# Context products of the second layer on quarters of the matrix array, with the probabilities turned in the bank of their scores

## The diff under test

The block diagonal goes. The transposes of a pair write into the bank that held its scores, and one scalar copy of 128 by 256 takes them into `turned_probs`. `PV` is made of 16 products of 64 keys by 64 value columns by 64 queries; the value half (`half`) chooses the half of the output partitions, the sequence of the two (`b`) chooses the half of the input rows and one of two banks, `PT` and `C`, now one tensor `PT_C`. Within a bank the two token tiles are interleaved (`(q t)`), and the output product reads its weights from `ctxT` with a stride of two elements. The scores of pair g + 2 wait for the copy of the turned probabilities of pair g.

```diff
@@ -293,7 +293,7 @@
         v += [sb(f"v_{n}", [P, NT, 2 * HD1]) for n in range(KV_EARLY, KV_SLOTS)]
-        blocks = [sb(f"blocks_{n}", [P, 2, NT, P]) for n in range(2)]
+        turned_probs = [sb(f"turned_probs_{n}", [P, T]) for n in range(2)]
@@ -303,7 +303,8 @@
         S = [bank(f"S_{n}") for n in range(2)]
-        PT, C, acc = bank("PT"), bank("C"), bank("acc")
+        PT_C = ctx.enter_context(nc.psum_tensor("PT_C", [P, 2, BANK], F32))
+        PT, C, acc = PT_C[:, 0, :], PT_C[:, 1, :], bank("acc")
@@ -315,7 +316,7 @@
         set_up_by_pool = signal("set_up_by_pool", named("POOL", "bv", "mask", "bias_keys"))
-        zeros = signal("zeros", ["v0", "early keys", "late keys", "blocks"])
+        zeros = signal("zeros", ["v0", "early keys", "late keys"])
         unit_hi = signal("unit_hi", [st[1:] for st in named("ACT", "hi")])
@@ -409,6 +410,22 @@
+        def context(b, odd, t):
+            return PT_C[:, b, odd * P:(odd + 1) * P].rearrange("p (q t) -> p t q", t=NT)[:, t, :]
+        def of_head(odd):
+            return PT_C[:, :, odd * P:(odd + 1) * P]
+        def by_row_half(tile, odd):
+            return tile[:, odd, :].rearrange("p (b n) -> p b n", b=2)
+        def tokens_of(tile, odd, t):
+            return tile[:, odd, :].rearrange("p (n t) -> p t n", t=NT)[:, t, :]
         def by_head(ap):
@@ -517,9 +534,6 @@
                     pool.memset(kT_late[:, :, :, :, SEQ], 0.0).then_inc(zeros.sem, 1)
-                    for n in range(2):
-                        last = pool.memset(blocks[n][:, :, :, :], 0.0)
-                    last.then_inc(zeros.sem, 1)
@@ -600,18 +614,12 @@
                     act.wait_ge(T_full.sem, T_full.after(st))
-                    if g == 0:
-                        act.wait_ge(zeros.sem, zeros.after("blocks"))
-                    pt = PT[:, 0:T].rearrange("p (t e q) -> p t e q", e=2, q=SEQ)
-                    for b in range(2):
-                        part = slice(b * SEQ, (b + 1) * SEQ)
-                        last = act.activation(blocks[g % 2][part, :, :, part].rearrange("p e t q -> p t e q"), pt[part, :, :, :], ACT.Copy)
-                    last.then_inc(T_taken.sem, 1)
+                    act.activation(turned_probs[g % 2][:, :], s_bank(("S", g))[:, 0:T], ACT.Copy).then_inc(T_taken.sem, 1)
                 elif kind == "PV":
                     for odd in range(2):
-                        act.activation(ctxT[g % CTX_SLOTS][0][:, odd, :], C[:, odd * T:(odd + 1) * T], ACT.Identity,
+                        act.activation(by_row_half(ctxT[g % CTX_SLOTS][0], odd), of_head(odd), ACT.Identity,
                                        bias=col("xv1", 2 * g + odd)).then_inc(ctx_hi.sem, 1)
@@ -790,8 +798,8 @@
                         dve.wait_ge(ctx_hi.sem, ctx_hi.after(st + (1,)))
-                        dve.scalar_tensor_tensor(ctxT[g % CTX_SLOTS][1][:, odd, :], C[:, odd * T:(odd + 1) * T], col("xv1", 2 * g + odd),
-                                                 ctxT[g % CTX_SLOTS][0][:, odd, :].bitcast(F32), ALU.add, ALU.subtract).then_inc(ctx_lo.sem, 1)
+                        dve.scalar_tensor_tensor(by_row_half(ctxT[g % CTX_SLOTS][1], odd), of_head(odd), col("xv1", 2 * g + odd),
+                                                 by_row_half(ctxT[g % CTX_SLOTS][0], odd).bitcast(F32), ALU.add, ALU.subtract).then_inc(ctx_lo.sem, 1)
                 elif kind == "up":
@@ -1012,7 +1020,7 @@
                     if before[0] == "S":
-                        pe.wait_ge(probs_done.sem, probs_done.after(("N", before[1])))
+                        pe.wait_ge(T_taken.sem, T_taken.after(("T", before[1])))
                     else:
@@ -1026,11 +1034,9 @@
                     pe.wait_ge(probs_done.sem, probs_done.after(("N", g)))
-                    if g >= 1:
-                        pe.wait_ge(T_taken.sem, T_taken.after(("T", g - 1)))
                     for t in range(NT):
                         first = t * P
-                        last = pe.transpose(PT[:, first:first + P], probs[g % 2][:, t * P:(t + 1) * P], const("ident"))
+                        last = pe.transpose(s_bank(("S", g))[:, first:first + P], probs[g % 2][:, t * P:(t + 1) * P], const("ident"))
                     last.then_inc(T_full.sem, 1)
@@ -1040,9 +1046,13 @@
                         for t in range(NT):
-                            first = odd * T + t * P
-                            last = pe.matmul(C[:, first:first + P], v[g % KV_SLOTS][:, t, odd * HD1:(odd + 1) * HD1], blocks[g % 2][:, odd, t, :],
-                                             start=True, stop=True)
+                            for half in range(2):
+                                for b in range(2):
+                                    keys = slice(b * SEQ, (b + 1) * SEQ)
+                                    own, of = slice(half * SEQ, (half + 1) * SEQ), odd * HD1 + half * SEQ
+                                    last = pe.matmul(context(b, odd, t)[own, :], v[g % KV_SLOTS][keys, t, of:of + SEQ],
+                                                     turned_probs[g % 2][keys, t * P + odd * SEQ:t * P + (odd + 1) * SEQ], start=True, stop=True)
                     last.then_inc(C_full.sem, 1)
@@ -1054,7 +1064,7 @@
                     w = unit(("qo", g))
-                    three_halves(pe, acc_half(a, t), lambda h, odd: ctxT[g % CTX_SLOTS][h][:, odd, t * P:(t + 1) * P],
+                    three_halves(pe, acc_half(a, t), lambda h, odd: tokens_of(ctxT[g % CTX_SLOTS][h], odd, t),
                                  lambda h, odd: w[h][:, UNIT // 2 + odd * D:UNIT // 2 + (odd + 1) * D], range(2),
```

## The program it belongs to

```python
def _cross_attention(q_in, kv_in, wq, bq, wk, bk, wv, bv, wo, bo, bias_k, bias_v):
    b, q_len, _ = q_in.shape
    t = kv_in.shape[1]
    qh = (q_in @ wq + bq).reshape(b, q_len, H, K)          # H = 16, K = 128, q_len = t = 64
    kh = (kv_in @ wk + bk).reshape(b, t, H, K)
    vh = (kv_in @ wv + bv).reshape(b, t, H, K)
    kh = jnp.concatenate([kh, jnp.broadcast_to(bias_k, (b, 1, H, K))], axis=1)
    vh = jnp.concatenate([vh, jnp.broadcast_to(bias_v, (b, 1, H, K))], axis=1)
    logits = jnp.einsum('bqhk,bthk->bhqt', qh, kh) / sqrt(K)
    weights = jax.nn.softmax(logits, axis=-1)
    ctx = jnp.einsum('bhqt,bthk->bqhk', weights, vh).reshape(b, q_len, H * K)
    return ctx @ wo + bo
```

## The kernel as it stood

| | |
|---|---|
| time, median of 3 runs | 211.91 us (211.19 to 212.36) |
| profiled execution, its own time | 211.76 us |
| its span, slowest core (all cores) | 209.6 us (207.1 to 209.6) |
| matrix engine (PE) busy | 197.3 us, 94%, 1702 products |
| vector engine (DVE) busy | 140.0 us, 67% |
| scalar engine (ACT) busy | 133.6 us, 64% |
| GpSimd (POOL) busy | 105.2 us, 50% |
| chain that ended last, PE's share | 80% of the span, of it L1044 7%, L1023 4%, L1033 2% |
| granted clock of PE, by core | 0.983 to 1.000 |

### Its profile

How to read it: one execution, slowest core, us unless ns; L and a number is a source line. 1 busy time by engine, 2 the same in 40 slices (tenths; PEclk the granted TensorE clock), 3 DMA queues, 4 the chain that set the end, 5 groups by cost and what they waited for, 6 DMA issues and landing times.

```text
span 209.6 us, 4364 instructions; the slowest of 8 cores (207.1 to 209.6 us)
## 1 busy us (share of the span) xinstructions
PE 197.3 (94%) x1702; PEld 186.9 (89%) x1702; DVE 140.0 (67%) x317; ACT 133.6 (64%) x263; POOL 105.2 (50%) x65
## 2 busy tenths in 40 slices
PE   7499997999989999999999999999999999989894
PEld 7497897989889989999999999998999999979894
DVE  2339996987895988874855547449574656637781
ACT  2324674485878279547787987778467896761830
POOL 3134775388444946469026480397903449005820
PEclk9769999999999999999999999999999999999999
DMA  5988996711377253876400504963632220200001
GB/s 97 295 199 174 220 322 160 224 38 50 133 267 254 60 195 148 298 154 168 139 0 3 200 5 163 277 210 117 188 103 106 99 100 3 100 0 3 0 5 50
DMA packets 9813, 27.91 MB, mean 133 GB/s; under 512 B 1184, under 2 KB 2496, under 8 KB 9792
## 3 DMA queue, kind: packets, MB, share of 16 engines
q1 hardware_dynamic: 9792, 27.62, 44.3%
HBM read 27.09 MB, written 0.52 MB: 132 GB/s over the span
## 4 chain that ended last, share of the span: by engine, by line
PE 80%; DVE 9%; ACT 3%; DMA 3%; POOL 2%; issue 1%; SPq 1%; DVEq 0%
PE fill L242 44%; PE acc L242 13%; PE C L1044 7%; PE S L1023 4%; DMA small_sb<-in_small 3%; PE PT L911 3%; PE S L952 2%; PE PT L1033 2%; PE C L974 1%; PE PT L962 1%; POOL ring_lo L492 1%; DVE S L732 1%; DVE S L734 1%; DVE peak L740 1%; DVE v L769 1%
## 5 line engine op out<-in xcount | busy, mean ns | idle before, releaser
L492 POOL TENSOR_TENSOR ring_lo<-stage,ring_hi 128x1024 fp32r<-128x1024 f32 (+1 forms) x38 | 91.7, 2426 | 66.7 <-ACT ring_hi L543 66.6
L543 ACT ACTIVATE ring_hi<-stage 128x1024 fp32r<-128x1024 f32 (+1 forms) x44 | 45.0, 1039 | 10.0 <-DMA stage<-in_w_units 9.2
L242 PE MATMUL fill<-hT_hi,ring_hi 128*128 128x256 f32 x108 | 32.5, 305 | 0.6 <-DVE hT_lo L686 0.6
L242 PE MATMUL fill<-hT_hi,ring_lo 128*128 128x256 f32 x108 | 30.6, 287 | 0.0
L242 PE MATMUL fill<-hT_lo,ring_hi 128*128 128x256 f32 x108 | 28.8, 285 | 0.0
L793 DVE SCALAR_TENSOR_TENSOR ctxT_lo<-C,small_sb,ctxT_hi 128x256 fp32r<-128x256 f32 x32 | 14.0, 478 | 17.7 <-ACT ctxT_hi L614 17.7
L242 PEld LDWEIGHTS fill<-hT_hi,ring_hi 128*128 128x128 f32 x108 | 21.1, 196 | 1.5 <-DVE hT_lo L686 0.9
L242 PEld LDWEIGHTS fill<-hT_hi,ring_lo 128*128 128x128 f32 x108 | 21.2, 196 | 0.0
L242 PEld LDWEIGHTS fill<-hT_lo,ring_hi 128*128 128x128 f32 x108 | 20.2, 195 | 0.0
L499 POOL TENSOR_TENSOR rstd<-mv,power 128x1 f32<-128x1 f32 x12 | 6.6, 556 | 25.6 <-DVE mv L646 25.3
L242 PE MATMUL fill<-c_hi,ring_hi 128*128 128x256 f32 x64 | 18.7, 293 | 0.6 <-DVE v L769 0.6
(11 more groups left out here) (130 smaller groups left out, 506.4 us busy)
## 6 DMA issues: line engine op xcount, KB each, us to landing
stage<-in_w_units SPq DMA_DIRECT2D x43, 512.0 KB, 4.7
bv_rel<-bv_scratch SPq DMA_DIRECT2D x8, 256.0 KB, 6.6
stage<-in_w_units SPq DMA_DIRECT2D x2, 256.0 KB, 6.2
rows_sb<-in_rows SPq DMA_DIRECT2D x1, 512.0 KB, 6.0
rows_sb<-in_rows SPq DMA_DIRECT2D x1, 384.0 KB, 9.3
x_sb<-in_x SPq DMA_DIRECT2D x1, 256.0 KB, 3.0
c_raw<-in_cT SPq DMA_DIRECT2D x1, 256.0 KB, 8.5
bv_scratch<-bv_raw SPq DMA_DIRECT2D x1, 256.0 KB, 4.5
```

The costliest lines, as they stand in the source:

```text
L242: done = pe.matmul(out, weights(a, part), moving(b, part), start=(first and n == 0), stop=(last and n == len(products) - 1))
L492: pool.tensor_tensor(lo, whole, hi.bitcast(F32), ALU.subtract).then_inc(unit_lo[False].sem, 1)
L543: act.activation(hi, whole, ACT.Copy).then_inc(unit_hi.sem, 1)
```

## Measured

The edit saved 0.53% of the run time.

| | before | after |
|---|---|---|
| time, median of 14 runs each | 211.57 us | 210.27 us |
| ratio to before | | 0.9947 (95% interval 0.9928 to 0.9966) |
| profiled execution, its own time | 211.76 us | 210.48 us |
| span of the slowest core (all cores) | 209.6 us (207.1 to 209.6) | 208.1 us (204.2 to 208.1) |
| first turned probabilities to the end of the last product, by core | 103.07 to 103.12 us | 101.94 to 101.97 us on seven cores, 102.84 on one |

What follows compares the result with a forecast made beforehand. Bound by the matrix engine, the kernel was to gain 3.0 to 5.1 us of context products and about 1 us of gaps, partly counted already, less at most some tenths for scalar work: 216.0 us, range 207.5 to 218.5 us.

Steps and rivals of the forecast that it cites:

- the sign: Whole kernel: predicted about 4 us slower; chances 0.62 slower by over 0.5%, 0.10 within 0.5%, 0.28 faster by over 0.5%.
- the matrix engine bounds this kernel and the sum is matrix time alone: Whole kernel: matrix engine busy 94% of the span; scalar copies and zeroing saved credited nothing or some tenths of a microsecond.
- quarters overlap by neighbouring products only, as the halves do: Context products: 32 records at 39 to 43 ns, 1.25 to 1.38 us a pair, 3.0 to 5.1 us more over 16 pairs.
- entering a tiled arrangement leaves a gap of 0.05 to 0.09 us: Before tiled products: estimated 0.05 to 0.09 us per pair, about 1 us in all, part already in the rates.
- the block before costs 1.06 us a pair: Context products before the change: eight records of 132 ns each per pair, 1.06 us, taken from their busy time.
- The rival that all four quarters run at once: Context products: about 21 ns a record, 0.69 us a pair, 0.37 us less, kernel near 206.0 us; chance of faster 0.28.
- strided weights are free: Output product: reading its weights with a stride was taken to cost nothing.

## Review

### Why the prediction was wrong

The kernel became faster because four quarters of the matrix array work at once, and the gain is small because changing the array's arrangement takes most of it back. Streaming the context products on four quarters of the matrix array at once saves about 0.42 us of the matrix engine's stream for each of 16 pairs, some 7 us: eight full-width records held the stream for 0.81 us and made the step behind the next product 0.08 us longer than usual, while 32 quarter records cost 32 x 14.6 ns = 0.47 us. Entering and leaving the quarters gives back 0.33 to 0.36 us for each pair, 5.3 to 5.8 us; reading the output product's weights with a stride of two gives back another 0.5 us. The last pair, where the matrix engine waits for other engines, gained 0.42 us by itself. The kernel went from 211.57 to 210.27 us (median, ratio 0.9947, interval 0.9928 to 0.9966), where 216.0 us had been forecast in a range of 207.5 to 218.5; the range held it, the sign was wrong. The stretch of the matrix engine from the first turned probabilities to the end shrank by 1.14 us.

- **That the matrix engine bounds this kernel and the sum is matrix time alone: held, but for one wait.** With nothing changed but that the turned probabilities go to the bank of their scores, that stretch took 103.07 to 103.10 us, as before. No run takes the scalar engine's 5.9 us alone. The trace before shows why they buy nothing: the only wait of the context products is that of the last pair, and there the vector engine's rest of the pair before ended it, at 185.88 us, when the scalar engine's copies were done at 185.83. This wait shrank from 1.00 us to 0.82, and the last pair's block with its neighbours gained 0.42 us in all, mostly because the block ahead of it gives its results sooner: the scalar engine starts on them 0.76 us after that block's start instead of 1.09.
- **That quarters overlap by neighbouring products only, as the halves do, so 39 to 43 ns a record and 1.25 to 1.38 us a pair: this step failed, and with it the sign.** The block of 32 records passes in 0.63 us. With the products done twice, 64 records pass in 1.10 us, so a record adds 14.6 ns. The starts of the single records show four of them, one for each quarter, within 20 ns, and the next four 58 ns later (that they are of four quarters follows from the program's order, and from the kernel with one quarter after the other, where a quarter alone starts one record in 58 ns). The halves of the scores, from which the prediction took its rate, start two records within 7 ns and the next two 58 ns later, 29 ns a record, so they were at full overlap all along and four quarters double that. The rest of their 39 ns was a fixed part of about 0.15 us per block, read as rate. The Trainium skill, TensorEngine Tiling (Array Packing), section Key Properties, says that different tiles load weights and multiply in parallel; the trace agrees, with four records in each 58 ns on four tiles and two on two. Part of the prediction's reasoning was true, that overlap needs neighbours on different quarters: with the products ordered quarter by quarter the block took 1.47 us and the kernel 223.63 us. But the order in the kernel changes the quarter with every product, which is two records, and that suffices for all four.
- **That entering a tiled arrangement leaves a gap of 0.05 to 0.09 us, about 1 us in all: right kind, mis-sized.** One more entry and exit costs 0.33 us (a full-width product between the quarter products instead of in front of them: 110.67 against 105.35 us in that stretch). The gap ahead of the block, 0.09 us, is the visible part; 0.16 us sit inside the block and some 0.1 us behind it. The Trainium skill, TensorEngine Tiling (Array Packing), section Key Properties, says that a change of the tiling mode drains the engine. No run here shows what the engine does in these 0.33 us; they are this kernel's price for the change.
- **That the block before costs 1.06 us a pair: mis-sized.** That is its busy time. The next product started 0.81 us after the block did, and the rest overlapped with it; with the 0.08 us behind, the block cost 0.89 us of stream. Over 16 pairs the sum took 2.7 us too much off, which brought the forecast nearer to the measured time than its other terms would have. That the range held the result is in part this luck.
- **The rival that all four quarters run at once, 0.69 us a pair instead of 1.06, and the kernel ends near 206.0 us: the right mechanism, with a wrong price.** The block's busy time came out at 0.69 us, and the kernel 4 us above this rival's time. The change took 0.36 us of busy time a pair, but 0.06 to 0.07 us of stream.
- **That strided weights are free: nearly.** With neighbouring weights the stretch took 101.46 us instead of 101.95; a load took 188 ns instead of 196.

The parts of the 1.14 us, from core 0 of both traces: taken from the product ahead of a block to the second one behind it, the stream came 0.06 to 0.07 us shorter for 12 pairs, 0.11 us for each of the first two, not at all for the ninth, where the next scores wait, and 0.42 us for the last: 1.42 us in all, of which the last pair alone is a third. The rest of the stretch became 0.28 us longer. With neighbouring weights it is 0.12 us shorter than before instead, so the stride costs 0.40 us there; where the 0.12 us come from is open.

### What to carry to other kernels

Price a change of the matrix engine's stream by the starts of the neighbouring products, not by the busy time of a group: here a block was busy for 1.05 us and held the stream for 0.81. Where another engine waits for the block's last result, the full duration counts, as for the last pair here. Price a tiled block as a fixed part plus a rate: the time of one block gives only their sum, and the starts of its single records, or a second block size, give both. Here a block of quarters pays about 0.33 us for its arrangement, so it should be long, or stand next to few full-width products; and products on different quarters should follow each other in the program (0.63 us against 1.47 for the same 32 records).

### What the runs showed that had not been expected

- A 64 by 64 by 64 f32 product on quarters adds two records of 14.6 ns each once the arrangement stands, against two of 111 ns for 128 by 128 by 128 (by the starts of the full-width records within a block before the change): between a seventh and an eighth of the time for an eighth of the work.
- A tile took a record of 64 or 65 f32 columns every 58 ns, whether it worked alone (most of the block with one quarter after the other), as one of two halves or as one of four quarters. With four products of one quarter in a row, only three of the next quarter's eight records start beside them.
- The matrix engine's stream is repeatable to 0.05 us over 100 us on different cores, while the time up to there varies by 2 us and more. The timed ratio could not tell a saving of 0.49 us (0.9944 against 0.9947); the stretch in the trace could.
- Single cores lose 0.5 to 1.3 us of that stretch with a hole in the stream, where the profile often says "issue" for the matrix engine or its weight loads: none of eight cores before, one of eight after and with neighbouring weights, five of eight with the products done twice. More instructions alone do not bring them: with the quarters one after the other, and with a full-width product in front or between, as many or more records ran and no core had one. What fills these holes wasn't tried. The slowest core sets the time, so they can take back a part of the gain.
